# First sequence of a fused attention and sign-weight MLP: loads issued by need, scores ahead of values, and one loop body for all fifteen steps

### What is the reference?

```python
q, k, v = x @ Wq.T, x @ Wk.T, x @ Wv.T            # split into 16 heads
qf, kf = softplus(q) + 1e-6, softplus(k) + 1e-6
# over t: kv += kf v^T; z += kf; out = (qf . kv) / (qf . z + 1e-6)
x = layernorm(x + out @ Wo.T)
w = where(k_i, 1.0, -1.0)                         # k0 512x1024, k1 1024x1024, k2 1024x256
h = relu(s0 * (concat(x, -x) @ w0)) * 2
h = relu(s1 * (h @ w1)) * 2
x = layernorm(x + s2 * (h @ w2))
```

### Which lines change?

The loads of the output projection's weights and of k2 wait until the swapped inputs of sequence 0 have landed. k1 is loaded in two halves, the first once k0 has landed, the second behind the inputs of sequence 1. In the opening the scores of the next chunk stand ahead of the values of this one, with the waits that this needs written out, and VectorE's and ScalarE's programs are reordered to match. The key projection done ahead is gone, with its bank and semaphore. All fifteen steps are in the loop, and their TensorE program begins with second key, first key, first query, second query; VectorE's first two clamps wait for both keys.

```diff
@@ SyncE
+            sp.wait_ge(xw_in.sem, xw_in.at(0, 16))
+            sp.dma_start(wo[:], ...).then_inc(wo_in, 16)
             sp.dma_start(k2_raw, ...).then_inc(k2_in, 16)
-            sp.dma_start(wo[:], ...).then_inc(wo_in, 16)
             for c in range(C):
                 load_rows(0, c)
-            sp.dma_start(k1_raw, ...).then_inc(k1_in, 16)
+            sp.wait_ge(k0_in, 16)
+            load_signs(0)
+            sp.wait_ge(k1_in, 16)
             reload(1)
+            sp.wait_ge(xw_in.sem, xw_in.at(1, 16))
+            load_signs(1)
@@ TensorE, opening
                 spread(1)
+                opening_scores(2)
                 opening_weigh(1)
-                opening_scores(2)
+                spread(2)
                 project_out(0, 1)
-                spread(2)
-                keys_ahead(0)
+                opening_scores(3)
                 opening_weigh(2)
-                opening_scores(3)
+                spread(3)
                 project_out(0, 2)
-                spread(3)
-                keys_ahead(1)
                 opening_weigh(3)
                 project_out(0, 3)
...
             def opening_scores(c):
+                pe.wait_ge(open_masked, 1 + c)
+                if c > 1:
+                    pe.wait_ge(open_kept, c - 1)
                 scores(c).then_inc(open_full, 1)
@@ TensorE, step
-                    if not ahead:
-                        project_k(b, 0)
-                    project_k(b, 1, 1 + ahead)
+                    project_k(b, 1)
+                    project_k(b, 0)
                     project_q(b, 0)
-                    if ahead:
-                        project_q(b, 1)
-                        pe.wait_ge(feat.sem, feat.at(b, 1))
+                    project_q(b, 1)
                 hidden1(f, 0, bank)
                 hidden1(f, 1, bank)
                 hidden1(f, 2, bank)
-                if att and not ahead:
-                    project_q(b, 1)
                 hidden1(f, 3, bank)
...
             opening()
-            step(1, 0, True)
-            with pe.Fori(1, B - 1) as f:
+            with pe.Fori(0, B - 1) as f:
                 step(f + 1, f)
@@ ScalarE, opening
                 keep_scores(1)
                 act.wait_ge(scal, 6)
-                act.wait_ge(k1_in, 16)
+                keep_spread(1)
+                keep_scores(2)
                 sign1(0)
-                keep_spread(1)
+                keep_spread(2)
+                high_x1(0, 0)
                 sign1(1)
-                keep_scores(2)
+                keep_scores(3)
                 sign1(2)
...
             def sign1(d):
+                act.wait_ge(k1_in, 16 if d < FT // 2 else 32)
@@ VectorE
-                elif n < G:
-                    dve.wait_ge(att_full.sem, att_full.at(b, n + 1))
+                if n < G:
+                    dve.wait_ge(att_full.sem, att_full.at(b, G if swapped else n + 1))
...
                 norm1(0, 0)
+                opening_mask(2, slice(0, PAIRS - 1))
+                opening_divide(1)
+                normalise1(0, 0)
+                norm1(0, 1)
+                opening_mask(3, slice(0, PAIRS - 1))
+                opening_divide(2)
+                normalise1(0, 1)
+                low_x1(0, 0)
+                norm1(0, 2)
+                low_x1(0, 1)
+                opening_divide(3)
                 first_weights(0)
+                normalise1(0, 2)
+                norm1(0, 3)
+                low_x1(0, 2)
+                first_weights(1)
+                normalise1(0, 3)
+                low_x1(0, 3)
-                for c in range(1, C):
...
-            step(1, 0, True)
-            with dve.Fori(1, B - 1) as f:
+            with dve.Fori(0, B - 1) as f:
                 step(f + 1, f)
```

More of the change, by code:

```diff
@@ L159, in layer_kernel @@
         last_ps = h1_ps + [s_ps[:, 0, :], s_ps[:, 1, :], att_ps[0][:], att_ps[1][:]]
-        ahead_ps = ffn_ps[0]
         KV = (C - 1) * G
@@ L179, in layer_kernel @@
         w0_ready, w12_ready = sem("w0_ready"), sem("w12_ready")
-        open_full, ahead_full = sem("open_full"), sem("ahead_full")
+        open_full = sem("open_full")
         open_masked, open_kept, open_cut = sem("open_masked"), sem("open_kept"), sem("open_cut")
@@ L262, in reload, with load_signs @@
                 load_x(b)
+            def load_signs(half):
+                n = FT // 2
+                sp.dma_start(k1_raw[:, half * n:(half + 1) * n, :],
+                             k1.rearrange("(g p) n -> p g n", p=P)[:, half * n:(half + 1) * n, :]).then_inc(k1_in, 16)
             def finish_rows(b, f, last=False):
@@ L287, in _ @@
             load_swapped(0)
+            sp.wait_ge(xw_in.sem, xw_in.at(0, 16))
+            sp.dma_start(wo[:], wo_t.rearrange("(g p) n -> p g n", p=P)).then_inc(wo_in, 16)
             sp.dma_start(k2_raw, k2.rearrange("(g p) n -> p g n", p=P)).then_inc(k2_in, 16)
-            sp.dma_start(wo[:], wo_t.rearrange("(g p) n -> p g n", p=P)).then_inc(wo_in, 16)
             for c in range(C):
                 load_rows(0, c)
-            sp.dma_start(k1_raw, k1.rearrange("(g p) n -> p g n", p=P)).then_inc(k1_in, 16)
+            sp.wait_ge(k0_in, 16)
+            load_signs(0)
+            sp.wait_ge(k1_in, 16)
             reload(1)
+            sp.wait_ge(xw_in.sem, xw_in.at(1, 16))
+            load_signs(1)
             finish_rows(0, None)
@@ L355, in ffn_bank, with project_k @@
                 return ffn_ps[n % 2]
-            def project_k(b, g, jobs=1):
+            def project_k(b, g):
                 ps = att_bank(b, g)
@@ L362, in project_k @@
                                    start=(d == 0), stop=(d == G - 1))
-                mm.then_inc(att_full.sem, jobs)
+                mm.then_inc(att_full.sem, 1)
             def project_q(b, g, first=False):
@@ L645, in opening_weigh, with step @@
                 mm.then_inc(num_full.sem, 1)
-            def step(b, f, ahead=False):
+            def step(b, f):
                 att = b is not None
@@ L810, in opening @@
                 act.wait_ge(scal, 6)
-                act.wait_ge(k1_in, 16)
+                keep_spread(1)
+                keep_scores(2)
                 sign1(0)
-                keep_spread(1)
+                keep_spread(2)
+                high_x1(0, 0)
                 sign1(1)
-                keep_scores(2)
+                keep_scores(3)
                 sign1(2)
-                high_x1(0, 0)
-                keep_spread(2)
+                keep_spread(3)
+                high_x1(0, 1)
                 sign1(3)
-                keep_scores(3)
                 sign1(4)
-                high_x1(0, 1)
-                keep_spread(3)
+                high_x1(0, 2)
                 sign1(5)
                 sign1(6)
-                high_x1(0, 2)
+                high_x1(0, 3)
                 sign1(7)
-                high_x1(0, 3)
             def split_half(g, par):
@@ L941, in _, with clamp @@
         def _(dve):
-            def clamp(b, n, ahead=False):
-                if ahead:
-                    dve.wait_ge(ahead_full, 1)
-                elif n < G:
-                    dve.wait_ge(att_full.sem, att_full.at(b, n + 1))
+            def clamp(b, n, swapped=True):
+                if n < G:
+                    dve.wait_ge(att_full.sem, att_full.at(b, G if swapped else n + 1))
                 else:
@@ L949, in clamp, with features @@
                     dve.wait_ge(feat.sem, feat.at(b, n - G + 1))
-                dve.tensor_scalar(soft[:, n % 2, :], ahead_ps[:] if ahead else proj_ps[n], CLAMP, None,
+                dve.tensor_scalar(soft[:, n % 2, :], proj_ps[n], CLAMP, None,
                                   ALU.min).then_inc(clamped.sem, 1)
-            def features(b, n, ahead=False):
+            def features(b, n):
                 dve.wait_ge(logged.sem, logged.at(b, n + 1))
@@ L957, in features @@
                 dve.scalar_tensor_tensor(out=to, in0=soft[:, n % 2, :], scalar=PHI_EPS,
-                                         in1=ahead_ps[:] if ahead else proj_ps[n], op0=ALU.add, op1=ALU.max).then_inc(feat.sem, 1)
+                                         in1=proj_ps[n], op0=ALU.add, op1=ALU.max).then_inc(feat.sem, 1)
             def prefix(b, g):
@@ L1043, in opening @@
                 scales()
-                clamp(0, 0)
+                clamp(0, 0, False)
                 clamp(0, 1)
@@ L1063, in opening @@
                 norm1(0, 0)
-                first_weights(0)
-                for c in range(1, C):
[L1066 to L1075, removed]
+                opening_mask(2, slice(0, PAIRS - 1))
[9 more added lines that the diff above has]
+                opening_divide(3)
+                first_weights(0)
+                normalise1(0, 2)
[4 more added lines that the diff above has]
+                low_x1(0, 3)
             def first_weights(g):
@@ L1113, in step @@
                 if att:
-                    clamp(b, 0, ahead)
+                    clamp(b, 0)
                     clamp(b, 1)
```

(2 more changed lines are left out.)

### What does the profiler show before the change?

The page is one execution under the profiler, slowest core; times in us unless marked ns, Lnnn a source line. Parts: engine busy times, 40 slices in busy tenths (PEclk is TensorE's granted clock), DMA queues, the critical chain, the costliest instruction groups (busy, mean ns, idle before and its releaser), DMA issues.

```text
span 1083.1 us, 25150 instructions
## 1 busy us (share of the span) xinstructions
PE 1072.7 (99%) x9778; PEld 645.6 (60%) x9778; DVE 766.1 (71%) x1342; ACT 453.2 (42%) x807; POOL 203.2 (19%) x450
## 2 busy tenths in 40 slices
PE   8999999999999999999999999999999999999998
PEld 5556556565665656656565565755656556565654
DVE  6867687676776767677676785867857687676753
ACT  5741716327162361724518144181541716326131
POOL 2212103021030210302113021120302103021011
PEclk9999999999999999999999999999999999999999
DMA  7211202122020120201112021120211202120010
GB/s 238 48 47 50 64 16 59 39 58 53 24 58 34 53 53 24 87 5 53 53 34 77 14 53 44 39 72 15 58 39 48 63 15 58 39 58 15 10 30 20
DMA packets 90663, 51.97 MB, mean 48 GB/s; under 512 B 63121, under 2 KB 81809, under 8 KB 90641
## 3 DMA queue, kind: packets, MB, share of 16 engines
q1 hardware_dynamic: 89104, 49.70, 17.0%
q0 software_dynamic: 528, 1.05, 0.3%
q10 hardware_dynamic: 1008, 0.92, 0.3%
HBM read 28.45 MB, written 8.39 MB: 34 GB/s over the span
## 4 chain that ended last, share of the span: by engine, by line
PE 96%; DVE 2%; DMA 1%; ACT 0%; issue 0%; POOL 0%; ACTq 0%; POOLq 0%; DVEq 0%
PE ffn_ps L526 41%; PE ffn_ps L540 10%; PE att_ps L488 6%; PE att_ps L499 5%; PE att_ps L383 5%; PE s_ps L510 5%; PE ffn_ps L510 5%; PE att_ps L361 4%; PE s_ps L370 4%; PE s_ps L415 4%; PE att_ps L482 2%; PE s_ps L421 1%; PE att_ps L460 1%; PE att_ps L443 1%; PE att_ps L444 1%; DMA s_raw<-s_dram 0%
## 5 line engine op out<-in xcount | busy, mean ns | idle before, releaser
L526 PE MATMUL ffn_ps<-h,w 128*128 128x512 f16 x2048 | 467.6, 379 | 0.0
L526 PEld LDWEIGHTS ffn_ps<-h,w 128*128 128x128 f16 x2048 | 193.0, 98 | 230.3 <-issue 14.8
L1027 DVE SCALAR_TENSOR_TENSOR h<-ffn_ps,h 128x512 f16<-128x512 f32 x190 | 126.0, 677 | 131.5 <-ACT h L789 131.5
L789 ACT ACTIVATE h<-ffn_ps 128x512 f16<-128x512 f32 x190 | 108.7, 589 | 221.5 <-PE ffn_ps L526 221.5
L771 ACT ACTIVATE x1p<-x,c 128x256 f16<-128x256 f32 x64 | 32.5, 508 | 303.7 <-DVE x L1012 303.7
L970 DVE TENSOR_TENSOR s_sb<-s_ps,causal 128x1024 f32<-128x1024 f32 x120 | 143.8, 1220 | 17.5 <-PE s_ps L421 17.5
L1228 POOL TENSOR_TENSOR rs<-mv,consts 128x1 f32<-128x1 f32 x64 | 13.1, 204 | 618.7 <-DVE mv L998 618.7
L540 PE MATMUL ffn_ps<-w,h 128*128 128x256 f16 x1024 | 114.5, 273 | 0.0
L976 DVE RECIPROCAL den<-den 128x256 f32<-128x256 f32 x60 | 104.7, 1745 | 7.0 <-ACT den L761 7.0
L540 PEld LDWEIGHTS ffn_ps<-w,h 128*128 128x128 f16 x1024 | 99.7, 98 | 14.2 <-DVE h L1027 0.2
L982 DVE TENSOR_TENSOR attn<-att_ps,den 128x256 f32<-128x256 f32 x60 | 25.5, 425 | 70.5 <-PE att_ps L488 70.5
(11 more groups left out here) (114 smaller groups left out, 1342.8 us busy)
## 6 DMA issues: line engine op xcount, KB each, us to landing
xw_sb<-x_w_dram SPq DMA_DIRECT2D x16, 512.0 KB, 4.7
x_sb<-x_dram SPq DMA_DIRECT2D x64, 128.0 KB, 2.1
out_dram<-y SPq DMA_DIRECT2D x64, 128.0 KB, 1.7
xt_sb<-x_t_dram SPq DMA_DIRECT2D x30, 256.0 KB, 2.8
h<-k_dram SPq DMA_DIRECT2D x1, 1024.0 KB, 10.7
h<-k_dram POOLq DMA_DIRECT2D x1, 1024.0 KB, 8.5
x1t<-x1p SPq DMA_TRANSPOSE x64, 2.6
xt_sb<-x_t_dram ACTq DMA_DIRECT2D x2, 256.0 KB, 3.4
```

Source lines behind the costliest of these rows:

```text
L526: mm = pe.matmul(ps[:], w1[:, d, m * P:(m + 1) * P], h1[:, h, d, :], start=(d == 0 and h == 0), stop=(d == FT - 1 and h == 1))
L789: act.activation(to[:, 0, m, :], of, ACT.Relu).then_inc(high_ready.sem, 1)
L1027: dve.scalar_tensor_tensor(out=to[:, 1, m, :], in0=of, scalar=0.0, in1=to[:, 0, m, :], op0=ALU.max, op1=ALU.subtract).then_inc(low_ready.s ...
```

### How fast was the old version?

| | |
|---|---|
| median of 3 runs | 1085.43 us (1084.07 to 1085.77) |
| profiled execution | 1084.87 us, span 1083.1 us |
| busy: PE, DVE, ACT, POOL | 1072.7, 766.1, 453.2, 203.2 us |
| granted TensorE clock, mean | 0.999 |
| PE busy in 0 to 10, 10 to 20, 20 to 30 us | 8.82, 9.52, 8.66 us |
| PE busy in 30 to 40, 40 to 50, 50 to 60 us | 9.36, 8.54, 10.00 us |
| PE busy in 60 to 100, 130 to 200, 200 to 264 us | 40.00, 70.00, 64.00 us |
| PE busy in 1020 to 1083 us | 57.83 us |

### What was predicted before the run?

TensorE was taken to bound the kernel, busy for all of every stretch cut between 60 and 264 us. 1085.4 less 0.9 us from the first sequence, with loads and steps at nothing, gave 1084.5 us, range 1082.9 to 1086.6.

### Faster or slower?

About level: a run takes 0.16% less time than it did.

The changed kernel takes 1083.25 us (median of 20 runs, 1082.33 to 1087.51) where the kernel before takes 1085.45 (20 runs, 1084.07 to 1088.11). The ratio is 0.9984, with a 95% interval of 0.9978 to 0.9990: 1.7 us less, between 1.1 and 2.4. The profiled execution takes 1083.27 us, with a span of 1081.5 us instead of 1083.1, at a mean granted clock of 0.999 as before. TensorE is busy for 1072.3 us, against 1072.7.

A forecast was written before the change was run, and what follows sets the result against it.

The forecast's parts named there:

- The order of the opening: First sequence: scores ahead of values fill TensorE's waits, so the first step's fifth hidden tile starts 0.9 us earlier, near 49.05.
- the wait for GpSimd's cut scores: First sequence: TensorE's 0.68 us wait, claimed to be filled partly, as the next scores need the first mask.
- the 0.6 us wait ahead of the last output projection: First sequence: claimed to be filled by scores ahead of values; the projection starts near 37.5 us instead of 38.59.
- Taking out the two halves of the key projection: First sequence: reason given for the last output projection starting near 37.5 us, as the half key projection no longer stands between.
- The loads, for which I counted nothing: Early first sequence: loads by need take contention away, but the early chain is VectorE's, so nothing was counted.
- The chain of 6.4 us on VectorE: First clamp (43.44 us) to fifth hidden tile (49.94): all VectorE's chain, 6.4 us, claimed to keep its length.
- The steps, predicted to cost nothing: Steps: first clamp waits for both keys, first low half ends near 182.5 us, fifth tile at 182.79; 0.3 us to spare.
- The strongest way to the other side: Loop: chain 0.5 us longer or ScalarE's key halving late; fifteen steps each wait 0.2 us, giving 1087.5 us.

### Why was the prediction right, and which of its steps missed?

The prediction was 1084.5 us, 0.9 less than before, with the loop unchanged. Measured were 1083.25 us and a ratio that stands for 1.7 us less (1.1 to 2.4), inside the stated range. The direction and the place were right, one term of the sum was left out.

**Main cause.** The time was won in the attention of sequence 0 and the first step, and nowhere else: from the first step's fifth hidden tile to the end both kernels take 1033.2 us. On the way from the first masking (VectorE's masking of the scores of chunk 0, the mark ahead of all that the change reorders) to that tile the change takes away 1.46 us (31.53 to 30.07), in two parts that runs with parts of the change separate. The loads alone give 0.48 us (31.05 with them alone, 31.04 with k1's load alone moved). Adding the new steps, with the key projection ahead taken out, gives 0.02 (31.03). Adding the next scores ahead of the values gives the last 0.96 (30.07). The 30.07 us stand in two traces, each other number in one; the medians of the kernels with parts of the change are too close together to tell these parts apart.

**The order of the opening, predicted as 0.9 us: right in size, not in each step.** The next scores do fill the wait for GpSimd's cut scores, which is gone from the list; with the old order and all else changed it is 1.9 us in three waits. But the 0.6 us wait ahead of the last output projection, which I counted as filled, is still 0.64 us: nothing stands between the last values and their projection in either order. I put this projection 1.09 us earlier (37.5 us instead of 38.59); it starts at 36.64. Counted from the first masking it comes 1.78 us earlier: 0.47 from the loads, 0.02 from the steps and the missing key projection, 1.29 from the order. Taking out the two halves of the key projection, the reason I gave for the earlier start, moves nothing by itself: without them TensorE waits for GpSimd in their place, until the next scores fill that wait. Behind this projection 0.33 us of the 1.29 is given back (see the last section), which leaves the 0.96. So that 0.9 us was close is in part luck: the win was larger than counted, and so was the loss behind it. No run has the new order with the key projection still done ahead, so what the order is worth beside it stays open.

**The loads, for which I counted nothing: the step that failed.** The reason given was that the early chain is VectorE's, so contention away from it is free. In the kernel before TensorE stopped in the middle of the scores of chunk 1, between 23.38 and 24.11 us, when no data was moving any more. The row was in the trace ("issue" 0.32 us, and 0.60 for the weight loads) and its cause was passed over. The stall follows the loads and not the program: with the old loads put into the changed kernel it comes back and the stretch is 0.63 us longer, and with k1 moved behind k0 in the kernel before it goes. In the two kernels with the stall the first 16 KB transfer of instructions after the start comes at 21 to 22 us; in the others it comes between 17 and 21 (20.1 us where k1 alone is moved). The Trainium skill, "Runtime: NRT & Kernel Launch", section "Instruction fetch mechanics", states that an engine's program is refilled in blocks of 16 KiB by a DMA queue of its own. The traces agree in size (0.02 MB in one packet on a queue of its own), but the row doesn't say whose program it is, and in the kernel before it begins at 21.5 us, 2.6 us ahead of the end of the stall. That the stall is TensorE waiting for that block is inferred from the eight traces, in which a first transfer after 21 us and the stall go together, and not seen. That k1's megabyte is the load that matters is shown.

**The chain of 6.4 us on VectorE, from the first clamp of the key features to the low half that the fifth tile needs: right.** From the first clamp at 41.83 to the fifth tile at 48.31 it takes 6.48 us after, and 6.50 before. The 6.4 us that I wrote is the length to the end of the first low half (43.44 to 49.84 us before), 0.1 us ahead of the tile.

**The steps, predicted to cost nothing with 0.3 us to spare: right.** TensorE is busy for all of 60 to 1000 us in both kernels. With the old order in the steps and all else changed, the loop took the same to within 0.04 us. The strongest way to the other side, a wait of 0.2 us in each step, didn't happen: the first low half (started at 180.24 us, 0.6 to 0.7 long) is done before the tile at 181.17.

**Not predicted: the steps' order is what lets the first step keep the gain.** With the old order in the steps (first key first, the second query behind three hidden tiles) and all else changed the first step gave back 1.31 us, as its first key waits 0.52 us for the bank of the last sum and its first hidden tile 0.77 us for the last transposed load. Second key first and both queries ahead of the hidden layer cover both. On its own, without the new order of the opening, the change of the steps gave 0.02 us; the parts don't add up when taken away one by one (0.63, 0.96 and 1.31 us) since what one part wins shows only where the others don't leave a longer wait.

**What stays open.** The medians of 20 runs are 2.2 us apart and those of a second group 1.97, the traced stretch gives 1.46; the intervals of the ratios (1.1 to 2.4 us and 0.2 to 2.7) hold it. Some of the rest may be an earlier start. In seven of the eight traces the first masking comes 11.4 to 11.5 us after VectorE begins on the scales, the first small load that it waits for (in the eighth, with the old order in the steps, 12.45 us). It begins on them at 5.8 to 6.8 us in the five traces in which wo, k2 and the rows wait, and at 6.4 to 7.5 in the three in which they don't. The groups overlap. With the new loads alone the medians were 0.55 us apart, beside 0.48 us in the stretch, so that run shows no further gain from the loads.

### What carries over to other kernels?

A wait marked "issue" in the middle of a run of equal instructions is worth a look at the instruction queue of the DMA view: here a megabyte issued at 9 us and first used at 25 cost 0.5 us of the critical engine, though the traces don't show by what path. When two changes meet at one place, take each away alone and also add them one after the other; the step order was worth nothing added early and 1.31 us removed late. In a loop bound by one engine, moving a dependent chain 1.7 us later was free, because its slack (0.3 us between the first low half and the tile that needs it) had been worked out first.

### What did the runs show of the hardware?

The last GpSimd power of the opening (128x1 elements) took 0.88 us instead of the usual 0.55 to 0.57 in all four traces with the new order of the opening, each time when VectorE had just started a 16-bit operation with two inputs in SBUF. The changed kernel's timeline:

```profile
39.23 0.68 DVE L1080 TENSOR_TENSOR w<-h 128x1024 f16<-128x1024 f16 x1
...
39.45 0.88 POOL L1230 TENSOR_TENSOR rs<-rs,consts 128x1 f32<-128x1 f32 x1
...
40.36 0.48 DVE L1006 SCALAR_TENSOR_TENSOR x<-x,mv,rs 128x256 f32<-128x256 f32 x1 [0.44 <-POOL rs L1230]
```

The row behind them, the last normalisation of the opening, waits for it. In the four traces with the old order that VectorE operation stands elsewhere, and the last power took 0.55 us. With the old order and all else changed:

```profile
40.70 0.55 POOL L1224 TENSOR_TENSOR rs<-rs,consts 128x1 f32<-128x1 f32 x1
```

From the last output projection to the fifth hidden tile it took 11.34 us there (37.90 to 49.24) and 11.67 us in the changed kernel (36.64 to 48.31), so 0.33 us of the gain at this projection was given back. One power earlier in the changed kernel GpSimd began first, at 36.25 us, 0.16 us ahead of such a VectorE operation, and took 0.55 us.

The Trainium skill, "SBUF — State Buffer", section "Who interferes with whom", states that a VectorE instruction with two inputs in SBUF contends with a GpSimd instruction that reads SBUF, as its second input comes through the shared read interface, and that the order of issue decides who blocks. The trace agrees: VectorE's operation ends at 39.91 us, and 0.42 us later GpSimd's is done. The VectorE operation was moved only together with the rest of the opening's order, not alone.
